# Reading the next batch's tile counts at the head of the result phase

### What does this kernel compute?

```python
# attention, per batch: queries from x (100 x 512), keys and values from ctx (1444 x 512)
Q, K, Vv = x @ Wq.T + bq, ctx @ Wk.T + bk, ctx @ Wv.T + bv      # split in 32 heads of 16
scores = where(mask != 0, einsum('blhd,bvhd->bhlv', Q, K) / sqrt(16), -inf)
attn_out = einsum('bhlv,bvhd->blhd', softmax(scores), Vv).reshape(B, L, 512) @ Wo.T + bo
points = layernorm(x + attn_out) * ln_g + ln_b
# graph, per batch: distances between the 512 channels of ctx
d2 = sq[:, :, None] + sq[:, None, :] - 2.0 * einsum('bdn,bdm->bnm', ctx, ctx)
idx = top_k(-d2, 8)
for i in range(4):
    p = leaky_relu(points)
    g = take_along(p, idx)
    points = (w_center[i] @ p + sum_k(w_neighbor[i] @ g)) / 9 + points
```

### What was edited?

The two loads of the next batch's counts move in both engines' programs. TensorE makes them as the first thing in `finish`, ahead of its wait for the sums, and no longer between the next batch's query products and the turn of the result's rows; the wait for `xT_ready` that stood with them goes (`queries` has the same wait). VectorE makes them ahead of `result()`, so ahead of the reciprocals, and no longer behind it.

```diff
@@ neighbours, VectorE
                     if at == RESULT_AT and not last:
 
+                        tiles = tiles_of(v, b + 1)
                         result()
-                        tiles = tiles_of(v, b + 1)
                     if i:
@@ finish, TensorE
             def finish(b, last_batch):
 
-                tiles = None
+                tiles = None if last_batch else tiles_of(pe, b + 1)
                 for e in range(2):
                     pe.wait_ge(pv_ready, b * 2 + e + 1)
                     for t in range(KC):
@@
                     pe.wait_ge(near_ready, b * KC + 1)
                     queries(b + 1, range(0, KC - 1))
-                    pe.wait_ge(xT_ready, b + 2)
-                    tiles = tiles_of(pe, b + 1)
                 else:
                     pe.wait_ge(pts_ready, b * BLOCKS)
```

### Where does the old version spend its time?

One profiled execution on the slowest core, in us unless ns is written; L12 is line 12 of the kernel. 1 busy time (PEld: TensorE's weight loads), 2 busy tenths in 40 slices (PEclk: granted clock), 3 DMA queues, 4 the chain that ended last, 5 costly groups with the idle time before them and its releaser, 6 DMA issues.

```text
span 568.0 us, 14794 instructions
## 1 busy us (share of the span) xinstructions
PE 521.9 (92%) x5384; PEld 382.0 (67%) x5385; DVE 400.0 (70%) x851; ACT 237.6 (42%) x445; POOL 218.1 (38%) x297
## 2 busy tenths in 40 slices
PE   5698889999999999999999999999999998999866
PEld 1487766667678677666776677667766777767555
DVE  4757765966877754498589858985898589655644
ACT  3346447312755216742174217421742175313521
POOL 7000127624661011764276427642764276101000
PEclk9799979999999999999999999999999999999969
DMA  8940003030303000303040304030303030000000
GB/s 257 343 128 2 1 2 109 31 112 16 110 29 111 0 0 14 108 29 111 0 122 29 111 0 122 29 111 0 122 29 111 0 122 16 1 1 14 2 0 15
DMA packets 18659, 35.08 MB, mean 62 GB/s; under 512 B 1660, under 2 KB 1760, under 8 KB 18636
## 3 DMA queue, kind: packets, MB, share of 16 engines
q1 hardware_dynamic: 18636, 34.78, 19.0%
HBM read 33.14 MB, written 1.64 MB: 61 GB/s over the span
## 4 chain that ended last, share of the span: by engine, by line
PE 65%; DVE 18%; issue 11%; DVEq 2%; DMA 1%; SPq 1%; POOL 1%; ACT 1%; POOLq 0%; ACTq 0%
PE psK L1079 11%; PE psS L1079 10%; PE psB L1060 9%; PE psA L1048 5%; PE psS L1286 4%; DVE tile_max L854 4%; DVE q_max L808 4%; PE psK L1298 3%; PE psK L1191 3%; PE psK L1200 2%; PE psS L1290 2%; DVE marked L933 2%; PE psA L1252 1%; PE psA L1286 1%; PE psS L1221 1%
## 5 line engine op out<-in xcount | busy, mean ns | idle before, releaser
L438 POOL TENSOR_TENSOR ctx_lo<-ctx,ctx_hi 128x256 f16<-128x256 f32 x168 | 127.3, 793 | 28.5 <-ACT ctx_hi L533 28.5
L494 POOL TENSOR_TENSOR diag<-strip,ident_half 128x128 f32<-128x128 f32 x32 | 17.8, 562 | 149.6 <-ACT strip L558 149.6
L566 ACT ACTIVATE u_hi<-psA 128x400 f16<-128x400 f32 x28 | 14.1, 504 | 95.8 <-PE psA L1048 95.7
L1079 PE MATMUL psK<-ctx_hi 128*128 128x256 f16 (+1 forms) x165 | 53.2, 322 | 0.2
L1079 PE MATMUL psK<-ctx_hi,ctx_lo 128*128 128x256 f16 (+1 forms) x165 | 53.2, 322 | 0.0
L1079 PE MATMUL psK<-ctx_lo,ctx_hi 128*128 128x256 f16 (+1 forms) x165 | 53.1, 322 | 0.0
L792 DVE TENSOR_TENSOR u_lo<-psA,u_hi 128x400 f16<-128x400 f32 x28 | 16.1, 575 | 47.3 <-ACT u_hi L566 47.3
L663 ACT ACTIVATE probs<-psS,mask_cur 128x400 f32<-128x400 f32 x72 | 40.0, 595 | 12.6 <-PE psS L1290 12.6
L1079 PE MATMUL psS<-ctx_hi 128*128 128x128 f16 (+1 forms) x176 | 44.1, 274 | 0.0
L1079 PE MATMUL psS<-ctx_lo,ctx_hi 128*128 128x128 f16 (+1 forms) x176 | 43.9, 273 | 0.0
L1079 PE MATMUL psS<-ctx_hi,ctx_lo 128*128 128x128 f16 (+1 forms) x176 | 43.8, 272 | 0.0
(11 more groups left out here) (290 smaller groups left out, 1357.3 us busy)
## 6 DMA issues: line engine op xcount, KB each, us to landing
ctx<-in_ctx SPq DMA_DIRECT2D x23, 768.0 KB, 4.7
ctx<-in_ctx SPq DMA_DIRECT2D x7, 512.0 KB
xq<-in_x SPq DMA_DIRECT2D x8, 200.0 KB
xr<-in_x SPq DMA_DIRECT2D x8, 200.0 KB
out<-pts SPq DMA_DIRECT2D x8, 200.0 KB
ctx<-in_ctx SPq DMA_DIRECT2D x21, 72.0 KB
k_stash<-in_L_xattn_Wq SPq DMA_DIRECT2D x1, 1024.0 KB, 8.9
k_stash<-in_L_xattn_Wk SPq DMA_DIRECT2D x1, 1024.0 KB, 11.2
```

Source lines behind the costliest of these rows:

```text
L438: piece = pool.tensor_tensor(ctx_lo[0:rows, i + t, cols], landing(c, o)[0:rows, t, cols], ctx_hi[0:rows, i + t, cols], ALU.subtract)
L494: pool.tensor_tensor(diag[:, i * P:i * P + P], strips[i][:, 0:P], ident_half[:], ALU.mult).then_inc(diag_ready, 1)
L1079: last = nc.tensor.matmul(strip_banks[k % 2][:, 0:D - k * P], left[:, c, k * P:k * P + P], right[:, c, k * P:D], start=i + j == 0, stop=False)
```

### How fast was the old version?

| | |
|---|---|
| time, median of 3 (us) | 571.02 |
| profiled execution, time (us) | 569.8 |
| its span (us) | 568.0 |
| granted TensorE clock, mean | 0.976 |
| TensorE matmul busy | 521.9 us, 92% |
| TensorE weight loads busy | 382.0 us, 67% |
| VectorE busy | 400.0 us, 70% |
| ScalarE busy | 237.6 us, 42% |
| GpSimd busy | 218.1 us, 38% |
| chain that ended last | PE 65%, DVE 18%, issue 11% |

### What did the forecast say?

VectorE sets the pace, with TensorE's path nearly as tight. VectorE's 0.85 us minus about 0.5 gives 0.35 us; 0.1 to 0.35 us over seven batches, most likely 2 us, takes 571.0 to 569.0 us, range 567.0 to 571.3.

### What happened to the run time?

Run time went up by 0.6%.

The changed kernel takes 573.64 us (median of 9 runs, 572.75 to 575.47), the kernel before 571.13 us beside it (9 runs). The ratio, taken over all the runs, is 1.006, 95% interval 1.0042 to 1.0079 (the two medians alone give 1.0044): slower by 0.4 to 0.8%, where no change to slightly faster was forecast. The profiled executions have spans of 571.9 and 568.0 us.

What follows compares the result with a forecast made beforehand.

Steps and rivals of the forecast that it cites:

- the price of TensorE's read in its new place: In front of the turned sums: the read hides partly under a 0.31 us weight-load standstill; turned sums 0.4 to 0.6 us later.
- VectorE's side: Read ahead of the reciprocals runs free under the last adjacency pass and 0.52 us wait; VectorE gains about 0.85 us a batch.
- TensorE's own path: Beside VectorE's chain, nearly as tight; row turn, before at 350.89 us, comes 0.1 us earlier, limiting gain to 0.1-0.35 us a batch.
- the strongest way to slower: Head read costs 1.2 us instead of 0.5, nothing queued; reciprocals net 0.35 us later, 573.5 us; slower by over 0.5%: 0.10.

### Why was the prediction wrong?

**The main cause of the slowdown is TensorE's read at the head of the result phase.** The read of the next batch's tile counts takes TensorE's queue some 1.5 us, and nothing covers it there. It leaves 1.57 us between the last weighted sum and the turned sums, where there was 0.09 us, and VectorE's reciprocals wait for the turned sums in all seven batches. With TensorE's read moved alone the kernel took 578.16 us against 570.82 us; with the read put eight matrix instructions later, behind the turned sums, 567.08 us; with one more load at the head 580.11 us, the gap 0.67 us longer.

**The step that failed** was the price of TensorE's read in its new place: "I expect the turned sums 0.4 to 0.6 us later". They came 1.48 us later. The prediction took the visible gap around the read of before (0.59 us of TensorE, 0.74 us of its weight loads) for the length of the read, and took off 0.31 us of a wait that stood in the new place. But the gap was only the uncovered end: the read's instructions lasted from 349.3 to 350.8 us, and query products already handed over kept the array busy until 350.3 us. At the head TensorE's queue was at the branch of the loop over batches from 351.0 us and came to the read at 351.4 us, just when the last weighted sum ended (351.37 us); why it ran no further ahead there is open. The 0.31 us covered nothing either, as the weight loads' idle time grew from 0.31 to 1.82 us, the whole read. The Trainium skill, page "Perfetto Trace Analysis", section "Tensor Engine Instruction (MATMUL, LD_WEIGHTS)", says that the sequencer goes on to the next instruction once it has pushed a matmul into the wait queue. This trace agrees: the read began 1.0 us before the query products ended.

**VectorE's side was right in direction, and roughly in size at the place itself.** The prediction took its read as free in front of the reciprocals and counted 0.85 us a batch. With that read moved alone the kernel became 3.0 us faster, ratio 0.9935. The second reciprocal was not delayed, and the step from it to the next neighbour rows fell from 1.75 to 0.78 us. But not all of these 0.97 us reached the end of the phase. The rests of the result (line 908) used to be ready when VectorE came; now they wait for ScalarE's rounding of the rows, and 0.17 us go back. The query masks took 3.37 us instead of 2.95 us, and 0.42 us go back; that last loss is of the kernel with VectorE's read alone moved, and the changed kernel, whose masks start later, took 2.95 us (361.38 to 364.33), as before.

**The sum per batch**, from the traces at full clock, from the end of the weighted sums to the start of the layer norm's first operation (L949): before 12.37 us (347.02 to 359.39), after 12.96 us (351.37 to 364.33), so 0.59 us more. It is made of 1.48 us for the bare read, less 0.10 us (the second reciprocal follows the turned sums' start by 1.12 us, not 1.22), less 0.97 us for VectorE's read, plus 0.17 us. Seven times 0.59 is 4.1 us; the spans differ by 3.9 us and the medians by 2.5 us. The same count gives plus 0.97 us for TensorE's move alone (1.48 less 0.10, and less 0.42 because the query masks, begun later, took 2.53 us) and minus 0.38 us for VectorE's alone, seven times 6.8 and minus 2.7 us, against 7.3 and minus 3.0 us timed. The two halves of the change add up.

These counts are surer than their closeness to the timed totals, which is partly luck. With the read behind the turned sums the count gives only minus 0.16 us a batch, 1.1 us in all, and 3.7 us were timed (567.08 against 570.82 us). Its profiled span is 3.2 us shorter than that of the kernel before, and some 1.5 us of that is the stretch at the lower clock in the last batch, which this run lacks (granted clock 1.00 from 475 to 492 us). With VectorE's read alone moved that stretch is missing too, but the turned sums of the first batch start at 91.4 us and not at 89.2 us, ahead of anything that the edit moved. The changed kernel and the one before have one such stretch each, so their difference does not rest on it: with TensorE's read at the head this batch took 12.96 us, with the read behind the turned sums 12.21 us.

**TensorE's own path** was to gain 0.1 us at the row turn and to hold the gain down. It did neither: the row turn came 4.27 us behind the end of the weighted sums (351.37 to 355.64) where it had come 3.87 us behind (347.02 to 350.89), and it was VectorE's lateness that set the phase.

**The case that the prediction named as the strongest way to slower**, the read costing its whole length since TensorE has no work queued ahead, with 573.5 us, is the one that happened (573.64 us). A time slower by over 0.5% was given one chance in ten. The cause was named rightly there, but its sizes were not: 1.2 us for the read less 0.85 us for VectorE's gain, 0.35 us a batch, where 0.59 us were measured. That the time lies so near is partly luck. The trace of the kernel before could have raised the chance: the read's start on TensorE's queue, 1.0 us before the products ended, showed that the gap was not the read's length, and in the kernel's text nothing of TensorE stands between the loop of the weighted sums and the turned sums.

### What carries over to other kernels?

Before a register load is moved, take the read's length from its first instruction on the engine's queue to its last, not from the idle time that it leaves: here 1.5 us against 0.59 us. Put it where matrix work that has no consumer waiting is already queued, or, on an engine that itself waits for another, under that wait; never between an engine's last product and the result for which the critical engine waits. Where one change moves a read on two engines, try each alone: here one half cost 7.3 us and the other gained 3.0 us.

### What did the runs show of the hardware that was not expected?

The eight query masks of VectorE (f16, 64 x 400) change their time with GpSimd's subtractions beside them. GpSimd's rows, first of VectorE's read moved alone, then of TensorE's moved alone:

```profile
354.34 4.32 POOL L438 TENSOR_TENSOR ctx_lo<-ctx,ctx_hi 128x256 f16<-128x256 f32 x6 [4.17 <-ACT ctx_hi L533]
```

```profile
359.75 4.18 POOL L438 TENSOR_TENSOR ctx_lo<-ctx,ctx_hi 128x256 f16<-128x256 f32 x5
```

And the masks in the chains of the same two kernels, all eight of the first, four of the second:

```profile
356.78 2.23 DVE q_max L808 x4
359.04 1.04 DVE q_max L808 x4
```

```profile
363.32 1.42 DVE q_max L808 x4
```

GpSimd ends at 358.66 us in the one, 1.91 us behind the masks' start at 356.75 us, and at 363.93 us in the other, 0.61 us behind their start at 363.32 us. Before and after, the overlap is 1.26 us and the first four masks take 1.84 and 1.85 us. The later four, with GpSimd idle, take 1.04 or 1.05 us in all of them, 0.26 us a mask. The longest single mask is recorded with 0.73 us, the shortest with 0.31 us. In the kernel with VectorE's read alone moved the masks overlap GpSimd by 0.65 us more than before and give back 0.42 us. The Trainium skill, page "SBUF — State Buffer", section "SBUF: two separate sides", in the list headed "Reading the diagram", says that VectorE in a 2-port mode and GpSimd take one shared port pair in turn, each for a whole instruction. The times agree with that, in that the masks slow only while GpSimd works. But ScalarE was busier there too (0.91 of the first 0.96 us of the masks before, 0.48 of the first 0.98 us with TensorE's read alone moved), and the overlap was not changed by itself, so the cause is inferred from these traces and not isolated.

A read of two values of a table in SBUF takes some 1.5 us on TensorE's queue, though each load itself is recorded with only about 0.3 us; one more load with its register arithmetic lengthened the gap by 0.67 us.
